# Mean and variance of the first eight sequences' x1 on ScalarE instead of VectorE

## The chip, the core and the metric

The kernel runs on one core of a Trainium2 chip (one of the chip's eight NeuronCores, with TensorE, VectorE, ScalarE, GpSimd and SyncE beside its 16 DMA engines). The metric is the device time of one execution in microseconds (us). In the profile's rows PE is TensorE's matmul, PEld its weight load, DVE is VectorE, ACT is ScalarE, POOL is GpSimd and SP is SyncE. A q behind an engine's name is its DMA queue.

## The reference

One transformer layer on 16 sequences of 128 tokens with 128 features: gated cross attention (16 heads of 8 features, no mask), then a gated mixture of 8 experts, of which only the last chosen expert (of the two best) leaves its result. The change touches the mean and variance inside the second layer norm.

```python
x = x + jnp.tanh(g_xattn[0]) * _L0_xattn_ref(_layernorm(x, axis=-1), ctx_1024, ctx_1024, ...)
x = x + jnp.tanh(g_ffn[0]) * _L0_ffn_ref(_layernorm(x, axis=-1), ...)

def _layernorm(x, axis=-1, eps=1e-05):
    m = jnp.mean(x, axis=axis, keepdims=True)
    v = jnp.var(x, axis=axis, keepdims=True)
    return (x - m) / jnp.sqrt(v + eps)

# _L0_ffn_ref: route on the normalised rows, then
for i in range(n_exp):
    wi = wf[:, i:i + 1]                       # weight of expert i, 0 where it isn't among the best two
    h = jax.nn.relu(xf * wi @ w1[i] + b1[i])
    y = h @ w2[i] + b2[i]
    out = jnp.where(wi > 0, y, out)
```

The value behind the first line is called x1 below. The second line needs mean and variance of each of its rows.

## The kernel before

Every engine has its own program, written out by hand in one order, and the engines meet by semaphores. After a front part (loads, first layer norm, projections of queries, keys and values) comes a software pipeline of 21 steps, `for n in range(STEPS)`, one loop for each of TensorE, ScalarE and VectorE. In step n the engines work on five sequences at once: the row maxima of the scores of sequence n (VectorE, `maxima(n, 0)` and `maxima(n, 1)`, line 710), the maxima turned and copied for sequence n-1, the exponentials of sequence n-3 (ScalarE, `exponent(s, 0)` and `exponent(s, 1)`, line 548), the product with the values for sequence n-4, and for sequence n-5 heads turned (`headsT`), output projection and the sum that gives x1 (`add_x`, line 850, which writes `routed`). VectorE's `weighted_heads` (lines 842 and 845) lies between.

Within a step TensorE's order is: first half of the shifted scores (line 1061), first half of the scores (line 1049), product with the values (1092), turned maxima (1097), turned heads (1100), the second halves of 1061 and 1049, then 1130 and 1134. The scores go to three PSUM pairs in rotation (`home`, `ahead`): a use of a pair waits until the use three before it has been read, by VectorE's maxima or by ScalarE's exponential.

Steps 2, 3, 6 and 7 hold pieces of the front part for sequences 8 to 15 (`FRONT_K`, `FRONT_Q`). In step 6 ScalarE writes `k_part` (`high("k", 3)`, line 503) and `xnT` behind its second exponential, and VectorE reads `k_part` in `take_rest` (line 663) before it goes on to `weighted_heads`. In step 7 the same is done for q, whose matmuls (lines 976 and 971) take the PSUM pair that `maxima(7, 0)` gives free.

The second layer norm and the routing go by groups of four sequences. In step n VectorE takes the statistics of x1 of sequence j = n-6: `moments(j)` (`bn_stats`, line 716) ahead of `maxima(n, 1)`, and `gather_moments(j)` (`bn_aggr`, line 720) behind it. In steps 9, 13 and 17 comes `second_veps(g)` (line 724, writes `veps`) behind them, which waits for the group's four sequences on semaphore `s_ag2` (x1_moments_ready). GpSimd raises it to the power -0.5 (`powers2`, line 406). Then VectorE does `choose(g)` in steps 10, 14 and 17, `weigh(g)` in 11, 15 and 18, and `to_places(g)` (lines 779 to 783, the last writes `rowpos`) in 11, 15 and 19. GpSimd also splits each sequence's maxima (`split_max`, lines 417 and 418) for TensorE's line 1097, and scatters the routed rows to memory (line 411).

After the loop the rows are read back by expert in 23 tiles, go through the expert's two matrices (lines 1148, 1157 and 1167), and GpSimd scatters each tile to the output (line 483).

Of the kernel before, what the change touches and what calls it, by code (L numbers as in the profile page):

```python
# [5 lines left out]
SEQS, QLEN, D = 16, 128, 128  # L6
# [41 lines left out]
def build(nc, io):  # L48
# [7 lines left out]
    with ExitStack() as ctx:  # L56
        def sb(name, shape, dt=fp32):
            return ctx.enter_context(nc.sbuf_tensor(name, shape, dt))
# [36 lines left out]
        stats2 = sb("stats2", [P, SEQS, 6])  # L95
        mv2 = sb("mv2", [P, SEQS, 2])
        veps2, rstd2 = sb("veps2", [P, SEQS]), sb("rstd2", [P, SEQS])
        xn = [sb(f"xn{u}", [P, CHUNK, D]) for u in range(RING)]
        xnT = [sb(f"xnT{u}", [P, CT]) for u in range(RING)]
        rest = {n: [sb(f"{n}_rest{u}", [P, CT]) for u in range(RING)] for n in "kq"}  # L100
# [116 lines left out]
        def wait(eng, s, value):  # L217
            if value > 0:
                eng.wait_ge(s, value)
# [12 lines left out]
        STEPS = SEQS + LAG_HT  # L232
        ACT_ROWS = 2
        FRONT_K, FRONT_Q, FRONT_G = {2: 2, 6: 3}, {3: 2, 7: 3}, {4: 2, 8: 3}
        CHOOSE, WEIGH, PLACE = {10: 0, 14: 1}, {11: 0, 15: 1}, {11: 0, 15: 1, 19: 2}

        def items(n):
# [32 lines left out]
        def group(g):  # L270
            return slice(g * GROUP, (g + 1) * GROUP)
# [215 lines left out]
        def _(act):  # L487
# [67 lines left out]
            def copy_max(m):  # L555
# [2 lines left out]
                    act.wait_ge(s_mrow[(m - 2) % 4], 16 * ((m - 2) // 4 + 1))  # L558
                A(nmaxT[m % 2][:, :], max_turned, ACT.Copy).then_inc(s_mtc, 1)

            for n in range(STEPS):
                q, m, s, v, h = items(n)
                if s is not None:
                    exponent(s, 0)
                if s is not None and n >= SEQS:
                    exponent(s, 1)
                if v is not None:
                    act.wait_ge(s_pv, v + 1)
                if m is not None:
                    act.wait_ge(s_mt, m + 1)  # L570
                if h is not None:
                    act.wait_ge(s_ht, h + 1)
                if v is not None:
                    wait(act, s_ott, v - 1)
                    A(oT[v % 2][:, :, :], pv_out, ACT.Copy).then_inc(s_ot, 1)  # L575
                if h is not None:
                    wait(act, s_wo, h)
                    A(headsT[:, :], heads_turned, ACT.Identity, bias=bv).then_inc(s_htc, 1)
                if m is not None:
                    copy_max(m)  # L580
                if m is not None and m < ACT_ROWS:
                    c, u = seq_of(m)
                    act.wait_ge(s_mtc, m + 1)
                    act.dma_start(qst[6:P:32, c, :, u], nmaxT[m % 2][:, :]).then_inc(s_mrow[m % 4], 16)
                if s is not None and n < SEQS:
                    exponent(s, 1)
                if n in FRONT_K:
                    high("k", FRONT_K[n])
                    turn_out(FRONT_K[n])
                if n in FRONT_Q:  # L590
                    high("q", FRONT_Q[n])
                    values(FRONT_Q[n])
                if n in CHOOSE:
                    gate_exp(CHOOSE[n])
                if n == 18:
                    gate_exp(2)
# [41 lines left out]
        def _(dve):  # L638
# [82 lines left out]

            def second_veps(g):
                dve.wait_ge(s_ag2, GROUP * (g + 1))
                V.tensor_scalar(veps2[:, group(g)], mv2[:, group(g), 1], EPS, None, ALU.add).then_inc(s_veps2, 1)

            GE = [P, GROUP, EXPERTS]

# [125 lines left out]
            for n in range(STEPS):  # L853
# [4 lines left out]
                    choose(CHOOSE[n])  # L858
                if n in WEIGH:
                    weigh(WEIGH[n])  # L860
                if 0 <= n - LAG_HT - 1 < SEQS:
                    moments(n - LAG_HT - 1)
                if q is not None:
                    maxima(q, 1)
                if n == 0:
                    first_gates()
                if 0 <= n - LAG_HT - 1 < SEQS:
                    gather_moments(n - LAG_HT - 1)
                if n in (9, 13, 17):
                    second_veps((n - 9) // GROUP)  # L870
# [365 lines left out]
```

## Time and profile before

| | |
|---|---|
| time, median of 3 runs | 176.56 us (176.2 to 176.66) |
| the profiled execution's own time | 174.79 us |
| its span | 173.0 us, so 1.79 us lie around the span |
| PE / PEld busy | 130.2 us (75%) / 103.2 us (60%) |
| DVE busy | 122.7 us (71%) |
| ACT busy | 95.2 us (55%) |
| POOL busy | 88.9 us (51%) |
| chain that ended last | POOL out L483 9%, PE pair L1157 5%, PE bank L1167 3% of the span |

The busy shares are averages over stages that have different limits: the loop runs from about 22 us to 104 us, the routing's last part to about 117 us, and the experts' stage to the end. The places that matter here lie between 42 and 90 us, steps 6 to 15 of the loop.

### The profile page before, as it was taken

What the parts mean: (1) busy time and instruction counts of PE and PEld (TensorE: products, weight loads), DVE (VectorE), ACT (ScalarE), POOL (GpSimd) and SP (SyncE); (2) the same over time, 40 slices, a digit from 0 to 9 for tenths busy, and PEclk for the clock granted to TensorE, in tenths of its full rate; (3) what the DMA queues carried; (4) which work ended last, traced back from release to release, by engine and by line L of the source; (5) the groups of instructions that cost most, each with busy time, mean ns of one, the idle gap of its engine ahead of it and who ended that gap; (6) DMA issues with size and microseconds to landing.
All of it is one profiled execution on the core that took longest, in us unless ns stands there. A gap on an engine that the chain in (4) does not pass through costs nothing. (4 is left out here: it accounts for less than half of the span.)

```text
span 173.0 us, 5194 instructions
## 1 busy us (share of the span) xinstructions
PE 130.2 (75%) x1655; PEld 103.2 (60%) x1655; DVE 122.7 (71%) x437; ACT 95.2 (55%) x236; POOL 88.9 (51%) x153
## 2 busy tenths in 40 slices
PE   7598839899999867687877630029978699999960
PEld 2147525677678645565655420029978599999950
DVE  5477995698869999999984788883234477667520
ACT  3055324677876756557557421536664677767620
POOL 8539878436343422383358026371028566656661
PEclk9999996999999999999789995555999999999995
DMA  4987898664446477966235001132323330010100
GB/s 116 294 233 204 219 208 185 180 154 112 122 108 165 110 212 212 330 193 227 67 108 169 17 2 34 36 92 79 72 53 85 95 97 22 26 44 30 34 0 0
DMA packets 18354, 20.53 MB, mean 119 GB/s; under 512 B 3012, under 2 KB 15815, under 8 KB 18132
## 3 DMA queue, kind: packets, MB, share of 16 engines
q1 hardware_dynamic: 16144, 16.95, 36.8%
q0 software_dynamic: 1248, 2.23, 3.9%
q10 hardware_dynamic: 936, 1.02, 1.9%
q8 instruction: 14, 0.23, 0.6%
q14 instruction: 12, 0.10, 0.2%
HBM read 10.88 MB, written 3.35 MB: 82 GB/s over the span
## 5 line engine op out<-in xcount | busy, mean ns | idle before, releaser
L710 DVE TENSOR_REDUCE smax<-pair 128x8 f32<-128x1024 f32 x32 | 38.7, 1216 | 1.2 <-PE pair L1049 1.1
L548 ACT ACTIVATE probs<-pair 128x1024 f32<-128x1024 f32 x32 | 32.2, 1012 | 7.5 <-PE pair L1061 6.7
L483 POOL DMA_INDIRECT out<-k_stack,token x23 | 23.2, 1008 | 24.0 <-DVE k_stack L932 12.7
L617 ACT ACTIVATE k_stack<-pair,q_stack 128x128 f32<-128x128 f32 x74 | 21.6, 367 | 14.6 <-PE pair L1157 13.3
L1157 PE MATMUL pair<-q_stack 128*128 128x128 f32 x184 | 26.0, 288 | 0.0
L1157 PEld LDWEIGHTS pair<-q_stack 128*128 128x128 f32 x184 | 24.1, 204 | 0.0
L411 POOL DMA_INDIRECT rows_dram<-routed,rowpos x16 | 16.0, 1002 | 14.2 <-DVE rowpos L783 10.8
L417 POOL CAST nmax<-smax 128x16 bf16<-128x16 f32 x16 | 3.1, 196 | 32.4 <-DVE smax L710 32.2
L1092 PE MATMUL bank<-probs,vall 128*18 128x128 f32 x512 | 18.7, 283 | 0.3 <-issue 0.3
L1167 PE MATMUL bank<-wexp,k_stack 128*128 x104 | 14.7, 287 | 0.7 <-issue 0.7
L1092 PEld LDWEIGHTS bank<-probs,vall 128*18 128x18 f32 x512 | 13.4, 100 | 2.9 <-issue 0.8
L915 DVE COPY q_stack<-wexp 128x516 f32 x18 | 7.8, 431 | 9.2 <-issue 8.4
L1049 PE MATMUL pair<-k_stack,q_stack 64*128 64x128 bf16 x256 | 12.3, 218 | 2.5 <-ACT probs L548 1.8
L1167 PEld LDWEIGHTS bank<-wexp,k_stack 128*128 128x128 f32 x104 | 13.5, 203 | 0.9 <-issue 0.9
L575 ACT ACTIVATE oT<-bank 128x256 f32<-128x256 f32 x16 | 6.1, 384 | 13.8 <-PE bank L1100 11.9
L605 ACT ACTIVATE q_stack<-q_stack 128x128 f32<-128x128 f32 x23 | 11.4, 499 | 4.2 <-DMA q_stack<-rows_dram 3.7
L1061 PE MATMUL pair<-q_stack,k_stack 64*128 64x128 bf16 x256 | 12.8, 226 | 0.2 <-DVE smax L710 0.2
L1167 PE MATMUL pair<-wexp,k_stack 128*128 x80 | 10.9, 279 | 2.4 <-ACT k_stack L617 2.4
L1167 PEld LDWEIGHTS pair<-wexp,k_stack 128*128 128x128 f32 x80 | 9.7, 192 | 3.0 <-issue 3.0
L1148 PE MATMUL pair<-first_pack,q_stack 128*128 128x128 f32 x23 | 6.8, 297 | 5.5 <-ACT q_stack L605 5.1
L1049 PEld LDWEIGHTS pair<-k_stack,q_stack 64*128 64x128 bf16 x256 | 8.0, 94 | 4.8 <-ACT probs L548 3.0
L1130 PE MATMUL bank<-first_pack,oT 128*128 128x128 f32 x32 | 6.6, 287 | 5.5 <-DVE rowpos L783 2.3
(166 smaller groups left out, 260.9 us busy)
## 6 DMA issues: line engine op xcount, KB each, us to landing
wexp<-in_wexp SPq DMA_DIRECT2D x8, 514.0 KB
k_stack<-k_part SPq DMA_DIRECT2D x24, 128.0 KB, 2.9
q_stack<-q_part SPq DMA_DIRECT2D x24, 128.0 KB, 2.7
q_stack<-rows_dram SPq DMA_DIRECT2D x23, 72.0 KB, 1.9
x<-in_x SPq DMA_DIRECT2D x4, 256.0 KB, 7.9
ctxT<-in_ctxT SPq DMA_DIRECT2D x3, 256.0 KB, 5.3
q_stack<-in_zeros SPq DMA_DIRECT2D x6, 128.0 KB, 3.7
rows_dram<-late_pack SPq DMA_DIRECT2D x1, 576.0 KB, 6.0
```

The lines of the kernel that those rows point to most:

```text
L411: pool.indirect_dma_start(rows_dram, bass.IndirectOffsetOnAxis(ap=rowpos[:, t:t + 1], axis=0), routed[:, t, :], None).then_inc(s_scat if t ...
L483: pool.indirect_dma_start(io["out"], bass.IndirectOffsetOnAxis(ap=token[:, t:t + 1].bitcast(u32), axis=0), result[t], None, bounds_check=T ...
L548: A(probs[s % 2][:, t].rearrange("p h g q -> p (h g q)"), pairs[home["shifted", s, t]][:, :], ACT.Exp, scale=HD ** -0.5).then_inc(s_exp, 1)
L605: A(scaled[t % R], rows[t][:, 0:D], ACT.Identity, bias=rows[t][:, SHIFT_AT:SHIFT_AT + 1], scale=rows[t][:, SCALE_AT:SCALE_AT + 1]).then_in ...
L617: ins = A(hidT[t % R][:, c, :], bank[1 + t % 2][:, c * P:(c + 1) * P], ACT.Relu, bias=w1cur[t % R][:, HID + c:HID + c + 1])
L710: V.reduce_max(smax[q % 2][:, :, CHUNK * t:CHUNK * (t + 1)], pairs[home["score", q, t]][:, :].rearrange("p (h g k) -> p h g k", h=2, g=CHU ...
L915: V.tensor_copy(w1cur[t % R], wexp[:, ds(e, 1), HC * D:WROW].rearrange("p a w -> p (a w)")).then_inc(s_w1, 1)
L1049: ins = M(out[:, at:at + P], qst[rows64(hp), c, g, u], kst[rows64(hp), c, g, u], start=True, stop=True)
L1061: ins = M(out[:, at:at + P], kst[rows64(hp), c, g, u], qst[rows64(hp), c, g, u], start=True, stop=True)
L1092: ins = M(pv_out[32 * j:32 * j + VZ, half, :], vall[:, v, CHUNK * half + j, VZ * r:VZ * (r + 1)], probs[v % 2][:, half, r, j, :], start=r ...
L1157: ins = M(out, w1cur[t % R][:, c * P:(c + 1) * P], rowsT[t % R], start=True, stop=True)
L1167: ins = M(out_place(t), hidT[t % R][:, c, :], wexp[:, ds(e, 1), c * D:(c + 1) * D].rearrange("p a d -> p (a d)"), start=c == 0, stop=c == ...
```

## The change

For sequences 0 to 7 (`ACT_MOMENTS = 2 * GROUP`) ScalarE takes mean and variance in two passes over the 128 features. The first is `Identity` with scale 1/128, whose accumulator gives the mean. The second is `Square` of (mean - x), whose accumulator gives 128 times the variance. The pass results themselves go to a scratch tile, `apart_from_mean`. The second pass waits for the first on `s_st2`, and each sequence's first pass waits for the one before on `s_ag2`. VectorE's `bn_stats` and `bn_aggr` remain for sequences 8 to 15, and `second_veps` of groups 0 and 1 also divides by 128 in its one instruction.

```diff
+        apart_from_mean = sb("apart_from_mean", [P, D])
+        ACT_MOMENTS = 2 * GROUP
 # ScalarE
+            def moments(j):
+                act.wait_ge(s_x1, j + 1)
+                wait(act, s_ag2, j)
+                A(apart_from_mean[:, :], routed[:, j, 0:D], ACT.Identity, scale=1.0 / D, accum_out=mv2[:, j, 0:1]).then_inc(s_st2, 1)
+                act.wait_ge(s_st2, j + 1)
+                A(apart_from_mean[:, :], routed[:, j, 0:D], ACT.Square, bias=mv2[:, j, 0:1], scale=-1.0,
+                  accum_out=mv2[:, j, 1:2]).then_inc(s_ag2, 1)
...
                 if s is not None and n < SEQS:
                     exponent(s, 1)
+                if 0 <= n - LAG_HT - 1 < ACT_MOMENTS:
+                    moments(n - LAG_HT - 1)
                 if n in FRONT_K:
                     high("k", FRONT_K[n])
 # VectorE
             def second_veps(g):
                 dve.wait_ge(s_ag2, GROUP * (g + 1))
-                V.tensor_scalar(veps2[:, group(g)], mv2[:, group(g), 1], EPS, None, ALU.add).then_inc(s_veps2, 1)
+                if GROUP * (g + 1) <= ACT_MOMENTS:
+                    V.tensor_scalar(veps2[:, group(g)], mv2[:, group(g), 1], 1.0 / D, EPS, ALU.mult, ALU.add).then_inc(s_veps2, 1)
+                else:
+                    V.tensor_scalar(veps2[:, group(g)], mv2[:, group(g), 1], EPS, None, ALU.add).then_inc(s_veps2, 1)
...
-                if 0 <= n - LAG_HT - 1 < SEQS:
+                if ACT_MOMENTS <= n - LAG_HT - 1 < SEQS:
                     moments(n - LAG_HT - 1)
                 if q is not None:
                     maxima(q, 1)
...
-                if 0 <= n - LAG_HT - 1 < SEQS:
+                if ACT_MOMENTS <= n - LAG_HT - 1 < SEQS:
                     gather_moments(n - LAG_HT - 1)
```

Two places show where the instructions go. The first is ScalarE's program in step 6, from the copy of the maxima to the first exponential of step 7, before the change:

```order
L559 ACTIVATE nmaxT<-bank 32x128 [waits max_rows_stored_3,max_rows_stored_1]
L548 ACTIVATE probs<-pair 128x1024 [waits shifted_halves_ready]
L503 ACTIVATE k_part<-pair,first_pack 128x512 [waits k_stack_1_filled,k_projected]
L513 ACTIVATE xnT<-pair 128x512 [waits x_gate_ready,xn_transposed]
L548 ACTIVATE probs<-pair 128x1024 [waits shifted_halves_ready,pv_done]
```

And the same place in the changed kernel, whose own line numbers are up to 13 higher here:

```order
L561 ACTIVATE nmaxT<-bank 32x128 [waits max_rows_stored_3,max_rows_stored_1]
L550 ACTIVATE probs<-pair 128x1024 [waits shifted_halves_ready]
L567 ACTIVATE apart_from_mean,mv<-routed 128x128 [waits x1_ready]
L569 ACTIVATE apart_from_mean,mv<-routed,mv 128x128 [waits x1_stats_ready]
L505 ACTIVATE k_part<-pair,first_pack 128x512 [waits k_stack_1_filled,k_projected]
L515 ACTIVATE xnT<-pair 128x512 [waits x_gate_ready,xn_transposed]
```

The two passes now stand between the step's second exponential and `k_part`. In the other seven steps they also stand right behind the second exponential.

The second place is VectorE's program in step 9, from the first half of the maxima to the sum that gives x1, before the change:

```order
L710 TENSOR_REDUCE smax<-pair 128x2x4 [waits score_halves_ready,max_split]
L716 BN_STATS stats<-routed 128x6 [waits x1_ready]
L710 TENSOR_REDUCE smax<-pair 128x2x4 [waits score_halves_ready]
L720 BN_AGGR mv<-stats 128x2 [waits x1_stats_ready]
L724 TENSOR_SCALAR veps<-mv 128x4 [waits x1_moments_ready]
L842 RECIPROCAL rsum<-bank 128x16 [waits output_projected,pv_transposed]
```

And in the changed kernel:

```order
L723 TENSOR_REDUCE smax<-pair 128x2x4 [waits score_halves_ready,max_split]
L723 TENSOR_REDUCE smax<-pair 128x2x4 [waits score_halves_ready]
L738 TENSOR_SCALAR veps<-mv 128x4 [waits x1_moments_ready]
L858 RECIPROCAL rsum<-bank 128x16 [waits output_projected,pv_transposed]
```

Both instructions on the statistics are gone, and `veps` keeps its place and its wait, which is now signalled by ScalarE. Step 13 has the same order.

## Rows read from the trace of the kernel before

**Rows 1.** The page: busy time, share of the span and instructions of each engine.
```profile
PE 130.2 (75%) x1655; PEld 103.2 (60%) x1655; DVE 122.7 (71%) x437; ACT 95.2 (55%) x236; POOL 88.9 (51%) x153
```

**Rows 2.** Windows: PE, PEld, DVE, ACT, POOL busy, clock, DMA.
```profile
42.70:51.30 8.60, 8.24 (x142) 6.15 (x140) 6.25 (x14) 6.86 (x15) 4.11 (x9) 1.00 0.42 111
58.20:76.70 18.50, 14.06 (x297) 10.14 (x301) 17.83 (x62) 10.68 (x21) 7.37 (x14) 1.00 0.77 230
76.70:89.10 12.40, 9.51 (x179) 7.03 (x179) 11.76 (x52) 8.28 (x16) 5.34 (x10) 0.86 0.49 149
```

**Rows 3.** Timeline of VectorE, step 10: start, us, engine, line, operation, [idle before].
```profile
62.21 0.29 DVE L716 BATCH_NORM_STATS2 stats<-routed 128x6 f32<-128x128 f32 x1
62.42 1.21 DVE L710 TENSOR_REDUCE smax<-pair 128x8 f32<-128x1024 f32 x1
63.55 0.17 DVE L720 BATCH_NORM_AGGREGATE mv<-stats 128x2 f32<-128x6 f32 x1
63.63 0.23 DVE L842 RECIPROCAL rsum<-bank 128x16 f32<-128x16 f32 x1
```

**Rows 4.** Groups of ScalarE by form: count, busy us, mean ns, idle before.
```profile
L611 ACT ACTIVATE q_stack<-pair 128x128 f32<-128x128 f32 x23 | 6.4, 280 | 1.2 <-PE pair L1148 1.0
L578 ACT ACTIVATE headsT<-bank,first_pack 128x128 f32<-128x128 f32 x16 | 5.8, 363 | 2.0 <-PE bank L1100 2.0
L535 ACT ACTIVATE gates<-row_pack 128x2 f32<-128x2 f32 x1 | 0.2, 203 | 0.0
```

**Rows 5.** Timeline of all engines, step 6.
```profile
43.07 1.12 PE L962 MATMUL pair<-ctxT,first_pack 128*128 128x512 f32 x2
...
43.56 1.00 ACT L548 ACTIVATE probs<-pair 128x1024 f32<-128x1024 f32 x1
...
44.46 0.66 ACT L503 ACTIVATE k_part<-pair,first_pack 128x512 bf16<-128x512 f32 x1
...
45.16 0.75 DVE L663 SCALAR_TENSOR_TENSOR k_rest<-pair,first_pack,k_part 128x512 f32<-128x512 f32 x1 [0.66 <-ACT k_part L503]
```

**Rows 6.** Timelines of TensorE, ScalarE and VectorE, step 7.
```profile
47.85 1.16 PE L976 MATMUL pair<-value_pack,ctxT 128*128 128x128 f32 x8 [0.36 <-DVE smax L710]
...
49.91 0.69 ACT L503 ACTIVATE q_part<-pair,first_pack 128x512 bf16<-128x512 f32 x1 [1.12 <-PE pair L971]
...
50.62 0.75 DVE L663 SCALAR_TENSOR_TENSOR q_rest<-pair,first_pack,q_part 128x512 f32<-128x512 f32 x1 [1.42 <-ACT q_part L503]
```

**Rows 7.** Timelines of TensorE, ScalarE and VectorE, step 9.
```profile
56.42 0.39 PE L1049 MATMUL pair<-k_stack,q_stack 64*128 64x128 bf16 x8
...
57.12 1.96 ACT L548 ACTIVATE probs<-pair 128x1024 f32<-128x1024 f32 x2
60.03 0.38 ACT L575 ACTIVATE oT<-bank 128x256 f32<-128x256 f32 x1 [0.96 <-PE bank L1100]
...
56.85 1.23 DVE L710 TENSOR_REDUCE smax<-pair 128x8 f32<-128x1024 f32 x1
...
58.20 0.17 DVE L724 TENSOR_SCALAR veps<-mv 128x4 f32<-128x4 f32 x1
```

**Rows 8.** Timelines of TensorE, ScalarE and VectorE, steps 13 and 14.
```profile
73.90 0.23 PE L1097 MATMUL bank<-half_pack,nmax 128*32 128x128 bf16 x1 [0.17 <-POOL nmax L418]
...
75.69 0.40 PE L1061 MATMUL pair<-q_stack,k_stack 64*128 64x128 bf16 x8
...
75.25 1.00 ACT L548 ACTIVATE probs<-pair 128x1024 f32<-128x1024 f32 x1
77.13 1.02 ACT L548 ACTIVATE probs<-pair 128x1024 f32<-128x1024 f32 x1 [0.89 <-PE pair L1061]
...
76.72 0.17 DVE L724 TENSOR_SCALAR veps<-mv 128x4 f32<-128x4 f32 x1
```

**Rows 9.** Timeline of TensorE, step 16, and waits of VectorE, 51 to 89.3 us.
```profile
89.39 0.41 PE L1130 MATMUL bank<-first_pack,oT 128*128 128x128 f32 x2 [1.27 <-DVE rowpos L783]
...
DVE q_rest L663 <- ACT q_part L503: 1.4, 1, 1.4
```

## The prediction

> **What bounds the kernel now.** I read the engines' shares first, then stretches of the loop, then the timelines at the places where an instruction is added, removed or newly waited for. Over the span the two busiest are PE with 130.2 us and DVE with 122.7 us, and ACT stands at 95.2 us [rows 1]. An average says little here, so the reader should look at the stretches. Between 58.2 and 76.7 us (steps 9 to 13) DVE is busy 17.83 of 18.50 us, and between 76.7 and 89.1 us 11.76 of 12.40 us. ACT is busy 10.68 and 8.28 us in the same stretches [rows 2]. From 51 to 89.3 us DVE has a single wait that is put down to another engine, the 1.42 us before `q_rest`, which ended at 50.62 us [rows 9]. So from step 8 to step 15 DVE is busy almost without a break. What it does there sets the time of the loop, and TensorE waits for it at 89.39 us, where the loop's tail begins [rows 9]. All of that tail, the scatter, the tables and the experts' stage hang on this point, so I take a shift at 77 us as a shift of the end.
>
> Before 51 us it is different. In step 6 and 7 DVE is busy only 6.25 of 8.60 us and waits for ACT and TensorE [rows 2]. There a DVE instruction less is worth nothing, and an ACT instruction more can be on the path.
>
> **What is removed.** In step 10 DVE works without a break, so start to start distances show the price of the two removed instructions: `bn_stats` at 62.21 us, the next instruction at 62.42 us, so 0.21 us, and `bn_aggr` at 63.55 us, the next at 63.63 us, so 0.08 us [rows 3]. That is 0.29 us a sequence, less than the 0.29 and 0.17 us that the rows give as durations, since neighbours overlap. For eight sequences it would be 8 x 0.29 = 2.3 us if DVE bound everywhere.
>
> **What is added, its price.** No ACT pass with an accumulator stands in the trace. The nearest rows are ACT's instructions on 128x128 elements: 280 ns for a plain copy, 363 ns with one per-partition operand (bias) [rows 4]. The first pass has a constant scale only and takes the copy's 0.28 us. The second has the mean as its bias and takes 0.36 us. Between them lies the wait for the first's own signal, for which I take 0.04 us. What reading out the accumulator costs, a for each pass, is unknown. It can be nothing, and the shortest ACT instruction of the trace, on 128x2 elements, takes 203 ns [rows 4], so a lies between 0 and 0.20 us. A read-out moves one number a partition and has little but the pipeline's end to wait for, so I take the middle, 0.10 us. The two passes then take 0.28 + 0.04 + 0.36 + 2a = 0.68 + 2a until the result is signalled, 0.88 us at the middle. ACT's next instruction can start about 0.09 us before the end of the one ahead (the exponential starts at 43.56 us, takes 1.00 us, and `k_part` starts at 44.46 us, 0.10 us before its end [rows 5]), so on ACT a sequence occupies 0.59 + 2a = 0.79 us.
>
> **Step 6, the pass in front of k_part.** `k_part` started at 44.46 us right behind the exponential. Its matmul had begun at 43.07 us and was 1.12 us long, so it was done at 44.19 us and ACT's order was what ended the wait. DVE idled 0.66 us for `k_part` until 45.16 us [rows 5]. The passes stand in between, so `k_part` and `k_rest` come 0.59 + 2a later: **+0.79 us**. The removed `bn_stats` and `bn_aggr` lay ahead of this wait and give back nothing. What is queued behind `k_rest` on DVE is `weighted_heads`, x1 and the maxima of step 7.
>
> **Step 7 and 8.** TensorE's matmuls for q wait for the maxima of step 7, 0.36 us at 47.85 us, `q_part` on ACT waits 1.12 us for those matmuls, and DVE waits 1.42 us for `q_part` [rows 6]. This ring goes from DVE through TensorE and ACT back to DVE, so the 0.79 us goes round it undiminished, and the 0.29 us removed on DVE ends in the wait for `q_part`: **0**. ACT's passes in this step, 0.79 us, fit into the 1.12 us. In step 8 the passes stand before an ACT wait as well. DVE saves 0.29 us there, but in step 9 it meets TensorE: the second scores started at 56.42 us and were done at 56.81 us, and the second maxima began at 56.85 us [rows 7]. TensorE had worked back to back up to them, so DVE's saving of step 8 and of step 9's `bn_stats` is waiting time again: **0**.
>
> **Step 9, the new wait.** `veps` ran at 58.20 us, and for this DVE now needs ACT's variance. ACT's two exponentials in one row start at 57.12 us and take 1.96 us together, so the first (step 9's second) hands over at about 57.12 + 0.90 = 58.02 us [rows 7]. The passes end at 58.02 + 0.68 + 2a, and with 0.04 us for the signal `veps` starts at 58.74 + 2a, **+0.54 + 2a = +0.74 us**. Queued behind it on DVE are `weighted_heads`, which TensorE's line 1100 waits for, x1, and the maxima of step 10. ACT itself has room: the second of the two exponentials comes 0.79 us later and the idle time ahead of `oT` at 60.03 us is 0.96 us [rows 7].
>
> **Steps 10 to 12.** DVE is the bound there, so the removed instructions count: 0.29 us in steps 10 and 11, and in step 12 `bn_stats` before the second maxima, 0.21 us. Up to the second maxima of step 12 that is **-0.79 us**. ACT's extra work falls into its idle time (10.68 busy of 18.50 us [rows 2]).
>
> **Step 13, the second new wait.** The second maxima of step 12 go through GpSimd to TensorE's line 1097, at 73.90 us with an idle time that GpSimd's `nmax` ended. From there the chain runs through line 1100 and `oT` to ACT's second exponential at 75.25 us [rows 8]. It hands over at 75.25 + 0.90 = 76.15 us, the passes and the signal add 0.72 + 2a, so against the old clock `veps` comes at 76.87 + 2a instead of 76.72 us [rows 8]: **+0.15 + 2a = +0.35 us**. The savings of steps 12 and 13 behind the maxima vanish in this wait. After step 13 VectorE takes the statistics itself, and nothing more changes.
>
> **The sum** is 0.79 + 0.74 - 0.79 + 0.35 = +1.1 us at the middle (0.49 + 6a with unrounded steps, so from +0.5 us at a = 0 to +1.7 us at a = 0.20). On the profiled execution: 174.79 + 1.1 = 175.9 us. The median of the runs shown is 1.77 us above that execution, which is the same program, so I put the shift on the median: 176.56 + 1.1 = 177.7 us.
>
> **A rule weighed against the trace.** By the rows ACT needs 0.28 and 0.36 us and more for what costs DVE 0.29 us. The Trainium skill, Perfetto Trace Analysis, section Identifying the Most-Contended Engine, says to optimise the engine with the highest occupancy and to judge TensorE by its weight loads. By that rule DVE (71%) is the one here, since PEld has 60%, and taking 2.3 us off it should give about 174.2 us. The trace bears it out between 58.2 and 89.1 us only.
>
> **The rivals.**
>
> First, the saving comes through: DVE is the bound almost everywhere from step 8, and the waits on ACT turn out short. This needs `veps` not to wait, that is ACT's second exponential some 0.7 us earlier against DVE than it is. Without the waits of steps 9 and 13 and with step 6 free, 8 x 0.29 = 2.3 us come off: 174.2 us. With the step 6 term kept it is 176.56 + 0.79 - 1.7 = 175.6 us. For it speaks ACT's idle share [rows 2]. Against it: `veps` has the exponential ahead of it in ACT's own order, and that ended after DVE had arrived at 58.20 us. I give it 14 in 100.
>
> Second, nothing measurable: a is near 0 and one of the waits, most likely that of step 13, is covered because DVE's gain of steps 10 to 12 doesn't reach the exponential. Then 0.49 - 0.15 = +0.3 us: 176.9 us. 20 in 100.
>
> Third, more than the sum. ACT idled 0.89 us before the exponential at 77.13 us, although its matmuls ran from 75.69 us for 0.40 us [rows 8]. If what it lacked there stands in front of the passes, `veps` of step 13 is later by that much too: 1.1 + 0.9 = +2.0 us, 178.6 us. The same comes from a read-out of 0.25 us, above my bound. Against it speaks that it happened once in these steps. 12 in 100.
>
> That leaves 54 in 100 for the forecast, 177.1 to 178.3 us.
>
> **How the numbers follow.** About 0.3% (0.5 us) can be told from no change. The forecast's lower end, +0.5 us, lies at this mark, so of its 54 some 5 go to the middle. Slower: 49 + 12 + 3 of the second rival = 64. Same: 17 + 5 = 22, and 14 are faster. The range leaves out the first rival's gain and the far side of the third: 176.1 to 178.8 us.
>
> **What would show it.** Rows of ACT on `apart_from_mean`, 16 of them, about 0.28 and 0.36 us, with or without a read-out row. DVE idle before `k_rest` about 1.5 us instead of 0.66 us, idle before `veps` of about 1 us in steps 9 and 13, put down to ACT. No shift before 44 us, +0.8 us at `q_rest`, +1.5 us at step 10's first maxima, +0.7 us at the last maxima of step 12 and +1.1 us from step 14 to the end. It is wrong if `k_rest` doesn't move, if `veps` doesn't wait, or if a shift at 77 us is not there at the end.

## The result, and the profile after

The changed kernel takes 178.84 us (median of 12 runs, 176.66 to 181.4) beside 176.08 us for the kernel before (12 runs). The ratio is 1.0133, with a 95% interval from 1.0086 to 1.0181: slower, by 1.5 us at the interval's lower end. Times in this document are medians of all runs and ratios compare the fast runs alone, since some executions of either kernel show a lower granted clock and take longer. The profiled execution of the changed kernel has a span of 177.0 us, against 173.0 us.

The page's first lines of the changed kernel, to be held against [rows 1]:

```profile
span 177.0 us, 5217 instructions
PE 135.0 (76%) x1655; PEld 106.2 (60%) x1655; DVE 120.6 (68%) x421; ACT 101.6 (57%) x268; POOL 88.3 (50%) x153
```

DVE lost 16 instructions and 2.1 us of busy time, ACT gained 32 rows and 6.4 us. For two instructions of DVE there are four rows on ACT, as the tile of the pass results shows (count; ns shortest/median/longest, first and last start):

```profile
L567 ACT ACTIVATE apart_from_mean<-routed x8: 292/292/302, 45.2 to 78.0; 128x128 f32<-128x128 f32 x8
L567 ACT ACTIVATION_READ_ACCUMULATOR apart_from_mean<-routed x8: 185/185/192, 45.4 to 78.2; 128x1 f32 x8
L569 ACT ACTIVATE apart_from_mean<-routed,mv x8: 401/402/403, 45.6 to 78.4; 128x128 f32<-128x128 f32 x8
L569 ACT ACTIVATION_READ_ACCUMULATOR apart_from_mean<-routed,mv x8: 185/186/187, 45.9 to 78.7; 128x1 f32 x8
...
  DVE veps L738: 1.4, 2
```

The last row says who waited for them: `veps`, twice, 1.4 us together.

**Step 6.** Timeline of ScalarE in the changed kernel (start, us, engine, line, operation, idle before):

```profile
44.31 1.00 ACT L550 ACTIVATE probs<-pair 128x1024 f32<-128x1024 f32 x1
45.22 0.29 ACT L567 ACTIVATE apart_from_mean<-routed 128x128 f32<-128x128 f32 x1
45.42 0.18 ACT L567 ACTIVATION_READ_ACCUMULATOR apart_from_mean<-routed 128x1 f32 x1
45.64 0.40 ACT L569 ACTIVATE apart_from_mean<-routed,mv 128x128 f32<-128x128 f32 x1
45.94 0.19 ACT L569 ACTIVATION_READ_ACCUMULATOR apart_from_mean<-routed,mv 128x1 f32 x1
46.04 0.67 ACT L505 ACTIVATE k_part<-pair,first_pack 128x512 bf16<-128x512 f32 x1
```

The pair occupies ACT from 45.22 to 46.04 us, 0.82 us. The timeline of VectorE, at the two ends of the stretch that is compared below (the second maxima of step 5 and the `veps` of steps 9 and 13):

```profile
40.39 1.23 DVE L723 TENSOR_REDUCE smax<-pair 128x8 f32<-128x1024 f32 x1 [0.53 <-PE pair L1065]
...
46.74 0.75 DVE L676 SCALAR_TENSOR_TENSOR k_rest<-pair,first_pack,k_part 128x512 f32<-128x512 f32 x1 [1.57 <-ACT k_part L505]
...
52.21 0.75 DVE L676 SCALAR_TENSOR_TENSOR q_rest<-pair,first_pack,q_part 128x512 f32<-128x512 f32 x1 [1.70 <-ACT q_part L505]
...
60.55 0.17 DVE L738 TENSOR_SCALAR veps<-mv 128x4 f32<-128x4 f32 x1 [0.89 <-ACT apart_from_mean L569]
...
72.63 2.35 DVE L723 TENSOR_REDUCE smax<-pair 128x8 f32<-128x1024 f32 x2
...
77.13 1.22 DVE L723 TENSOR_REDUCE smax<-pair 128x8 f32<-128x1024 f32 x1 [0.26 <-PE pair L1065]
...
78.91 0.17 DVE L738 TENSOR_SCALAR veps<-mv 128x4 f32<-128x4 f32 x1 [0.55 <-ACT apart_from_mean L569]
```

In the kernel before, the same stretch begins at the second maxima of step 5, and holds this pair of maxima in step 12 (timeline of VectorE):

```profile
39.63 1.23 DVE L710 TENSOR_REDUCE smax<-pair 128x8 f32<-128x1024 f32 x1 [0.52 <-PE pair L1049]
...
72.08 1.21 DVE L710 TENSOR_REDUCE smax<-pair 128x8 f32<-128x1024 f32 x1
```

The stretch ends at TensorE's instruction of step 16 that stood at 89.39 us [rows 9], in the changed kernel here (timeline of TensorE):

```profile
91.58 0.41 PE L1146 MATMUL bank<-first_pack,oT 128*128 128x128 f32 x2 [1.27 <-DVE rowpos L799]
```

Measured from the second maxima of step 5, which no part of the change reaches, the comparison is free of what the front part happened to take (0.76 us more here). The granted clock is not the same in the two stretches: in the changed kernel it is 0.50 from 69 to 71 us (step 11), where the kernel before has 1.00. **The whole stretch took 49.76 us before and 51.19 us after, +1.43 us.** Start to start:

| from, to | before | after | difference | forecast |
|---|---|---|---|---|
| second maxima of step 5, `k_rest` | 5.53 | 6.35 | +0.82 | +0.79 |
| `k_rest`, `q_rest` | 5.46 | 5.47 | +0.01 | 0 |
| `q_rest`, `veps` of step 9 | 7.58 | 8.34 | +0.76 | +0.74 |
| `veps`, second maxima of step 12 | 13.88 | 13.21 | -0.67 | -0.79 |
| those maxima, `veps` of step 13 | 4.64 | 5.15 | +0.51 | +0.35 |
| `veps` of step 13, line 1130 of step 16 | 12.67 | 12.67 | 0 | 0 |

(The second maxima of step 12 are at 73.76 us in the changed kernel; the row above holds both, and its end less the 1.22 us of one is that start.)

The two spans differ by 4.0 us: 0.76 us of it lies ahead of the stretch, 1.43 us in it, and the rest behind it, where the change has no instruction. Much of that rest is the granted clock. Windows of 5 us (PE, PEld, DVE, ACT, POOL busy, clock, DMA share, GB/s), of the changed kernel:

```profile
140.00:145.00 5.00, 5.00 (x32) 5.00 (x32) 2.59 (x8) 2.45 (x10) 2.01 (x5) 0.66 0.38 99
```

The kernel before:

```profile
140.00:145.00 5.00, 5.00 (x47) 5.00 (x46) 3.53 (x11) 3.63 (x14) 3.13 (x6) 1.00 0.28 74
```

TensorE is busy for the full 5 us in both and issues 32 matmuls in one and 47 in the other; 0.66 is a mean of its two levels. Whether this belongs to the change had to be tested.

### The profile page after: what moved, and what is told of

The parts are those of the page before. It is cut to its first block and busy times, and to the rows that moved or that the text cites. A ratio compares the mean times of both kernels' runs of the same rounds, so it can differ in the third digit from the quotient of the medians.

```text
span 177.0 us, 5217 instructions
## 1 busy us (share of the span) xinstructions
PE 135.0 (76%) x1655; PEld 106.2 (60%) x1655; DVE 120.6 (68%) x421; ACT 101.6 (57%) x268; POOL 88.3 (50%) x153
## 5 line engine op out<-in xcount | busy, mean ns | idle before, releaser
L1173 PE MATMUL pair<-q_stack 128*128 128x128 f32 x184 | 26.8, 294 | 0.0
L1173 PEld LDWEIGHTS pair<-q_stack 128*128 128x128 f32 x184 | 24.8, 209 | 0.0
L1183 PE MATMUL bank<-wexp,k_stack 128*128 x104 | 15.2, 294 | 1.1 <-issue 1.1
L1065 PE MATMUL pair<-k_stack,q_stack 64*128 64x128 bf16 x256 | 13.2, 229 | 2.6 <-ACT probs L550 1.5
L1183 PEld LDWEIGHTS bank<-wexp,k_stack 128*128 128x128 f32 x104 | 14.1, 210 | 1.3 <-issue 1.3
L1065 PEld LDWEIGHTS pair<-k_stack,q_stack 64*128 64x128 bf16 x256 | 8.6, 99 | 5.0 <-ACT probs L550 2.8
L1077 PEld LDWEIGHTS pair<-q_stack,k_stack 64*128 64x128 bf16 x256 | 7.9, 99 | 4.7 <-issue 1.9
```

The costliest lines, as they stand in the source:

```text
L1065: ins = M(out[:, at:at + P], qst[rows64(hp), c, g, u], kst[rows64(hp), c, g, u], start=True, stop=True)
L1077: ins = M(out[:, at:at + P], kst[rows64(hp), c, g, u], qst[rows64(hp), c, g, u], start=True, stop=True)
L1173: ins = M(out, w1cur[t % R][:, c * P:(c + 1) * P], rowsT[t % R], start=True, stop=True)
L1183: ins = M(out_place(t), hidT[t % R][:, c, :], wexp[:, ds(e, 1), c * D:(c + 1) * D].rearrange("p a d -> p (a d)"), start=c == 0, stop=c == ...
```

## The experiments

All stand beside the kernel before. Where a stretch is named it is the one above, 49.76 us in the kernel before. Two theories stood at the start. **A:** the loss is the forecast's three waits in the loop, and what lies behind the stretch is chance of the execution. **B:** the change also costs 1.8 us in the experts' stage.

**The change once more**, no edit.

> The changed kernel once more, unchanged. From the first scores' reading in step 5 (second maxima) to TensorE's line 1146 in step 16 the first traces show 49.76 us before and 51.19 us after, +1.43 us, and the rest of the longer span (0.76 us ahead of step 5, 1.8 us in the experts' stage) goes with TensorE's granted clock. Theory A (only the three places of the loop are the change's, the clock is chance of the execution): this stretch is 51.2 us again within 0.2 us, the experts' stage from line 1146 to the end differs from the first trace by a microsecond or more either way, and the ratio to before comes out at 1.007 to 1.011. Theory B (the shift moves the low clock into the experts' stage for good): that stage is again 1.8 us longer than before's and the ratio is 1.012 to 1.016.

180.16 us beside 177.74 us, ratio 1.0101 [1.0058, 1.0143]. The stretch is 51.28 us (+1.52). The four pieces up to `veps` of step 9 and from it to that of step 13 are 6.35, 5.46, 8.35 and 18.45 us (6.35, 5.47, 8.34 and 18.36 in the first trace): the loop's loss repeats, and with a granted clock of 1.00 from 60 to 90 us, so the low clock of the first trace in step 11 cost nothing. But what stands in step 13 is not the same (timeline of VectorE):

```profile
78.94 1.22 DVE L723 TENSOR_REDUCE smax<-pair 128x8 f32<-128x1024 f32 x1 [0.99 <-PE pair L1065]
...
80.08 0.16 DVE L738 TENSOR_SCALAR veps<-mv 128x4 f32<-128x4 f32 x1
```

`veps` does not wait here. The time lies in 0.99 us of pause before the second maxima instead of 0.26 us, and ACT's last read-out row, from 79.79 us for 0.19 us, ends while those maxima run. Behind the stretch this execution takes 86.4 us, the changed kernel's first trace 85.4 us and the first trace of the kernel before 83.6 us, so here neither theory is decided.

**The passes behind k_part in step 6.** In step 6 alone they stand behind `k_part` and `xnT`.

```diff
-                if 0 <= n - LAG_HT - 1 < ACT_MOMENTS:
+                if n not in FRONT_K and 0 <= n - LAG_HT - 1 < ACT_MOMENTS:
                     moments(n - LAG_HT - 1)
                 if n in FRONT_K:
                     high("k", FRONT_K[n])
                     turn_out(FRONT_K[n])
+                    if 0 <= n - LAG_HT - 1 < ACT_MOMENTS:
+                        moments(n - LAG_HT - 1)
```

> In step 6 alone ScalarE's two passes stand behind k_part and xnT instead of ahead of them. If the order ahead of k_part is the cause of the first term, DVE's idle time before k_rest falls from 1.57 us to about 0.7 us, and the stretch from step 5's second maxima to line 1146 in step 16 is 0.6 to 0.8 us shorter than the changed kernel's 51.19 us: 50.4 to 50.6 us. Rival (the passes' time is on ScalarE's path wherever they stand in step 6): 51.0 to 51.3 us.

178.83 us, ratio 0.9994 [0.9939, 1.0049]. The first piece is 5.53 us again, as before, and `k_rest` waits half as long (timeline of VectorE):

```profile
45.80 0.75 DVE L678 SCALAR_TENSOR_TENSOR k_rest<-pair,first_pack,k_part 128x512 f32<-128x512 f32 x1 [0.75 <-ACT k_part L505]
```

The stretch is 50.46 us. The order on ACT in step 6 alone cost 0.82 us.

**`veps` of steps 9 and 13 behind x1.** VectorE's instruction stands at the end of its step, so that `weighted_heads` and `add_x` do not queue behind its wait.

```diff
-                if n in (9, 13, 17):
+                if n in (17,):
                     second_veps((n - 9) // GROUP)
...
                 if n in PLACE:
                     to_places(PLACE[n])
+                if n in (9, 13):
+                    second_veps((n - 9) // GROUP)
```

> In steps 9 and 13 second_veps stands behind the sum that gives x1 instead of ahead of weighted_heads. If the two waits on ScalarE's variance are the cause of the terms of steps 9 and 13, they are gone from DVE's waits but for 0.2 us, 0.6 to 0.7 us come off in step 9 and 0.7 to 0.8 us in step 13, and the stretch is 49.6 to 49.9 us, about that of the kernel before. Rival (the loop is then held by ScalarE's longer steps, since every step has 0.95 us more of it): 50.6 us or more.

178.82 us, ratio 1.0064 [1.0009, 1.0119]. The stretch is 50.71 us: 0.48 us less than in the changed kernel's first trace. That is not the expected 49.6 to 49.9 us but inside the rival's range. The waits on ACT are gone (timeline of VectorE, steps 9 and 13):

```profile
59.83 0.35 DVE L866 SCALAR_TENSOR_TENSOR routed<-bank,gates,x 128x136 f32<-128x136 f32 x1
60.31 0.17 DVE L738 TENSOR_SCALAR veps<-mv 128x4 f32<-128x4 f32 x1
...
76.95 1.22 DVE L723 TENSOR_REDUCE smax<-pair 128x8 f32<-128x1024 f32 x1 [0.98 <-PE pair L1067]
```

From `q_rest` to the second maxima of step 12 it takes 20.88 us instead of 21.55 us, so the move in step 9 gave 0.67 us, as expected, and ScalarE's longer steps do not hold the loop there. Step 13 gave none: DVE idles 0.98 us before its second maxima, where the first trace of the changed kernel has 0.26 us. From the second maxima of step 12 to the end of the stretch this kernel takes 18.01 us, the changed kernel 17.82 and 17.91 us. More on this pause below.

**Both moves.**

> Both moves together. Theory: the stretch is 48.8 to 49.2 us, some 0.7 us below the kernel before's 49.76 us, which is what the removal on VectorE in steps 10 to 13 is worth, and the ratio to before is 0.993 to 0.998. Rival (ScalarE's longer steps hold the loop): 49.8 us or more, and no gain against before.

176.19 us (6 runs), ratio 0.987 [0.9799, 0.9941]. The stretch is 49.17 us, as expected, 2.02 us less than in the changed kernel and 0.59 us less than in the kernel before; the ratio is lower than the 0.993 to 0.998 expected. The pause is 0.26 us in this trace, and from the second maxima of step 12 to the end it takes 17.29 us: 0.53 us less than the changed kernel's first trace, which has the same pause, and no less than the kernel before (17.31 us). So the whole gain over the kernel before lies ahead of step 13.

**The kernel before, twice more**, no edit: the second for its trace alone.

> The kernel before, unchanged, for its trace. In the first traces the stretch between the first matmuls to a pair at the line of the down products (127.82 us) and the second such (136.35 us) is 8.53 us before, and 9.13 to 9.35 us in the five traces of kernels with passes on ScalarE; from there to the end of the span it is 36.65 us before and 38.2 to 38.4 us in the five. Theory A (these differences are the change's): they come out within 0.15 us of 8.53 and 36.65 again. Theory B (chance of one execution, which was fast for this kernel, 174.79 us against a median of 176 to 178): 36.65 becomes some 38 us. The loop's stretch from the second maxima of step 5 to line 1130 in step 16 is 49.76 us again, within 0.1 us, in both.

> The same once more, for a third trace of the kernel before: as for the one ahead of it.

The first gave 177.12 us, ratio 0.9981 [0.9932, 1.003], so for one and the same kernel the interval is some 0.5% to either side. Its stretch is 51.4 us, not the 49.76 us expected, and has 1.6 us more than the first trace, all of it in the piece between the two `veps` (20.15 instead of 18.52 us), where the granted clock falls (0.66 between 70 and 75 us, with the same 5 us at 1.00 in the first trace). The second has a span of 177.0 us and a stretch of 49.77 us. Its experts' stage answers theory B (windows of 5 us of this execution of the kernel before):

```profile
140.00:145.00 5.00, 5.00 (x35) 5.00 (x34) 2.43 (x8) 2.55 (x9) 1.82 (x5) 0.72 0.38 98
```

The kernel before shows the low clock here too, 35 matmuls instead of 47, and from TensorE's second group of line 1167 that writes a `pair` (136.35 us in the first trace) to the end it takes 38.23 us, against 36.65 us in its own first trace and 38.28 us in the changed kernel. The 8.53 us between the first and the second such group, too, belong to that one execution: the kernel before has 9.37 and 9.35 us in its other two traces, the changed kernel 9.18 and 9.34 us. So neither the low clock at 140 us nor the longer piece ahead of it needs the change. How often the low clock comes is another matter, taken up under the sum below.

**The passes alone.** ScalarE makes the passes into a tile of its own (`mv_act`), which nobody reads; VectorE keeps its statistics and waits for nothing new.

```diff
+        apart_from_mean, mv_act = sb("apart_from_mean", [P, D]), sb("mv_act", [P, SEQS, 2])
+        s_first_pass, s_second_pass = sem("first_pass_done"), sem("second_pass_done")
...
+            def moments(j):
+                act.wait_ge(s_x1, j + 1)
+                wait(act, s_second_pass, j)
+                A(apart_from_mean[:, :], routed[:, j, 0:D], ACT.Identity, scale=1.0 / D, accum_out=mv_act[:, j, 0:1]).then_inc(s_first_pass, 1)
+                act.wait_ge(s_first_pass, j + 1)
+                A(apart_from_mean[:, :], routed[:, j, 0:D], ACT.Square, bias=mv_act[:, j, 0:1], scale=-1.0,
+                  accum_out=mv_act[:, j, 1:2]).then_inc(s_second_pass, 1)
...
+                if 0 <= n - LAG_HT - 1 < 2 * GROUP:
+                    moments(n - LAG_HT - 1)
```

> The kernel before with ScalarE's passes added into tiles that nobody reads; VectorE keeps all its statistics and waits for nothing new. Theory (only the passes in front of k_part are on a path, the seven other pairs fall into ScalarE's idle time): DVE waits 0.66 + 0.82 = 1.5 us for k_rest, and the loop's stretch is 49.76 + 0.82 = 50.6 us, at most 50.8. Rival (every pair of passes costs something, so the loop's other terms come from ScalarE's load): 51.2 us or more.

179.4 us (6 runs), ratio 1.0131 [1.0046, 1.0217]. The stretch is 50.63 us, +0.87 us, of which 0.82 us stand in the first piece (6.35 us); the pieces behind it are 5.47, 7.57, 18.56 and 12.68 us, those of the kernel before. So the other seven pairs of passes cost next to nothing by themselves, and the wait of step 9 comes from `veps` needing them; in step 13 this kernel lacks the pause as well as the wait, so it can't tell the two apart. In this trace the clock at 140 us is 1.00, and the last part takes 36.64 us, with all of the passes made. The group-to-group piece named in the expectation below is 9.35 us here and 9.36 us with the removal alone, as in the kernel before.

**The removal alone.** Mean 0 and variance 1 stand in for the first eight sequences' statistics. This leaves that computation out; there are no passes. It was run twice.

```diff
+            V.memset(mv2[:, 0:2 * GROUP, 0], 0.0)
+            order.after(V.memset(mv2[:, 0:2 * GROUP, 1], 1.0))
...
-                if 0 <= n - LAG_HT - 1 < SEQS:
+                if 2 * GROUP <= n - LAG_HT - 1 < SEQS:
                     moments(n - LAG_HT - 1)
```

> The kernel before without the sixteen instructions on the statistics of the first eight sequences on VectorE, and no passes on ScalarE: mean 0 and variance 1 are written once at the start in their place, so the second layer norm of these sequences is left out. Theory (VectorE is the bound in steps 10 to 13 and not in steps 6 to 9): the loop's stretch is 49.76 - 0.8 - 0.1 to 0.4 = 48.6 to 48.9 us. Rival by occupancy (VectorE is the bound everywhere): 49.76 - 2.3 = 47.5 us. If the longer pauses in the experts' stage come from VectorE's shorter program, that stage's 8.53 us become 9.1 us or more here and stay 8.5 us with the passes alone.

> Constants (mean 0, variance 1) stand in place of the statistics of the first eight sequences, so this leaves out that computation, and ScalarE makes no passes. The gain of VectorE's removal by itself: if the removed 2.3 us of VectorE were all on the path, 47.5 us for the stretch from the second maxima of step 5 to oT of step 16; by my theory only those of steps 10 to 13 and a little of step 9 count, 48.6 to 48.9 us in an execution whose granted clock is full in the loop. 49.7 if nothing counts.

The times are 176.91 us, ratio 0.9948 [0.9889, 1.0008], and 176.76 us (6 runs), ratio 0.9893 [0.9797, 0.9988]. Both traces have the low clock in places between 70 and 85 us, as the second trace of the kernel before has, so the stretch (50.9 and 50.81 us) can't be held against 49.76 us. Ahead of that both say the same: up to `k_rest` 5.52 us and on to `q_rest` 5.47 us, no gain, and from `q_rest` to `veps` of step 9 7.37 instead of 7.58 us, so 0.21 us for the instructions removed by then. From that `veps` to the second maxima of step 12 they take 13.21 and 13.20 us instead of 13.88 us, the same as the changed kernel with its passes (13.21 us). So steps 10 to 12 give 0.67 us, and the passes take nothing of it. What step 13 gives is hidden by the low clock.

**Only sequences 4 to 7**, with `veps` of group 1 behind x1. **Sequences 4 to 9**, which adds steps 14 and 15. And **both moves once more**. The edit of the first against the changed kernel, at its core (the second has `range(4, 10)`; ScalarE has semaphores of its own, and a group with sequences of both kinds gets two instructions on `veps`):

```diff
-        ACT_MOMENTS = 2 * GROUP
+        ACT_MOMENTS = range(4, 8)
...
-                if 0 <= n - LAG_HT - 1 < ACT_MOMENTS:
+                if n - LAG_HT - 1 in ACT_MOMENTS:
                     moments(n - LAG_HT - 1)
...
-                if n in (9, 13, 17):
+                if n in (9, 17):
                     second_veps((n - 9) // GROUP)
...
+                if n == 13:
+                    second_veps((n - 9) // GROUP)
```

> Only sequences 4 to 7 take their statistics on ScalarE; sequences 0 to 3 stay with VectorE, and the instruction on veps that waits for ScalarE stands behind the copies into x1 in step 13. The stretch from the second maxima of step 5 to oT of step 16 is read (49.76 us in the kernel before, 51.19 in the changed one, 49.17 with both moves). My theory: ScalarE's passes for sequences 4 to 7 lie where ScalarE has room, the six steps 10 to 12 are shorter on VectorE only for those sequences whose statistics left it, step 6 and step 9 are as in the kernel before. All of the gain comes from steps 10 to 13: 49.1 to 49.3 us, a time about 0.3% below the kernel before. Rival (no gain from any removal): 49.8 or more.

> The statistics of sequences 4 to 9 on ScalarE, those of 0 to 3 and 10 to 15 on VectorE; each instruction on veps stands where its wait is over. Two more pairs of bn_stats and bn_aggr (0.29 us each) leave VectorE in steps 14 and 15. My theory: where VectorE is what the others wait for and ScalarE's passes have time, the full removal is the gain: 48.5 to 48.8 us for the stretch from the second maxima of step 5 to oT of step 16, some 0.6 us below group_1 alone, a time about 0.6% below the kernel before. Rival: in steps 14 and 15 ScalarE's own chain decides (as in step 13), so that the two added sequences give nothing: 49.1 to 49.3 us. Second rival: they cost 0.8 us each there as in step 6: 50 us or more.

> The kernel with both moves once more, beside the two others on the same chip. If its 49.17 us for the stretch from the second maxima of step 5 to oT of step 16 belongs to the kernel, it is 49.1 to 49.3 again; if the VectorE pause of 1 us ahead of the second maxima of step 13, which three other executions showed, comes by chance, it may be 49.9 here. Ratio to the kernel before by the loop alone: 0.997.

| | time, us | ratio | stretch, us | pause before the second maxima of step 13, us |
|---|---|---|---|---|
| sequences 4 to 7 | 178.48 | 0.9933 [0.9863, 1.0004] | 51.51 | 2.00 |
| sequences 4 to 9 | 178.63 | 0.9953 [0.9889, 1.0018] | 49.34 | 0.97 |
| both moves again | 177.78 | 0.9984 [0.9927, 1.0042] | 49.90 | 0.98 |
| kernel before, run beside them | 178.95 | | | |

Both moves again ended at the value that was named for the case that the pause comes by chance, 49.90 us: the pieces up to `veps` of step 9 are those of the first trace of both moves to 0.01 us, and the piece from there to `veps` of step 13 is 18.54 instead of 17.81 us. So the 0.59 us gain of that first trace is one of two values that the same program takes, and the ratio does not repeat either. Sequences 4 to 9, with the same pause, is 0.56 us shorter than both moves again. Of this, 0.45 us lie behind `veps` of step 13 (11.58 instead of 12.03 us), where two pairs of `bn_stats` and `bn_aggr` are worth 0.58 us; the line of TensorE that ends the stretch waits for ACT's `oT` there and no longer for VectorE. The other 0.11 us lie ahead, where sequences 0 to 3 stayed on VectorE. The expected 48.5 to 48.8 us was not reached and the value is at the first rival's 49.1 to 49.3 us; less the 0.71 us by which this pause exceeds one of 0.26 us it would be 48.6 us (an estimate). The 11.58 us speak against that rival. Sequences 4 to 7 had the low clock in step 13 (mean 0.83 from 70 to 80 us) and a pause of 2.00 us; up to `veps` of step 9 it is 18.57 us, the value of the kernel before, as expected, and from there to the second maxima of step 12 it is 13.23 us (13.22 us with sequences 4 to 9) instead of 13.88 us, so the gain of steps 10 to 12 is there. The expected 49.1 to 49.3 us were missed by what follows: the low clock, the pause and 0.46 us of waiting for ACT before `veps`. No ratio of the three excludes 1.

## Why the prediction was right

The direction was right, and so were the mechanisms of steps 6 and 9, which make 1.6 us of loss; step 13 fits in one of two traces. The sum of the loop was 0.3 to 0.4 us too small, 1.1 us forecast and 1.43 and 1.52 us in two traces. The whole time moved by more: 1.1 us forecast, 2.3 and 1.8 us by the two ratios, and the median of 178.84 us stands at the upper end of the stated range (178.8 us), not at the 177.7 us forecast. Point by point:

**The price of the passes.** Between the passes' first start and ACT's next instruction 0.79 us were forecast and 0.82 us measured. The read-out is a row of its own of 0.185 us, of which the overlap hides part. The bare passes were 0.292 and 0.402 us against the rows' 0.28 and 0.36 us, so without read-outs the pair would occupy 0.29 + 0.04 + 0.40 - 0.09 = 0.64 us, and the other 0.18 us are a = 0.09 us for each read-out, near the 0.10 us that was taken. That it came near is luck: the choice of the middle had no row behind it. The Trainium skill, ScalarE: Activation LUTs, section What ACT_TABLE_LOAD costs, gives an instruction with immediate scale and bias as 186 ns and 0.833 ns an element, and about 280 ns where the bias is a pointer. By it 128 elements take an estimated 293 and 387 ns. The first agrees with the trace's 292 ns, the second is 15 ns below its 402 ns.

**Step 6.** +0.82 us for +0.79 us. The wait of `k_rest` went from 0.66 us [rows 5] to 1.57 us. It is undone by moving the passes behind `k_part`, and it comes back in the kernel with the passes alone. Cause shown.

**Steps 7 and 8.** Nothing, as forecast. The wait before `q_rest` grew from 1.42 to 1.70 us, which is where the 0.29 us removed on DVE went. `q_part`'s idle time on ACT fell from 1.12 us [rows 6] to 0.45 us, which is where the passes of step 7 went.

**Step 9.** +0.76 us for +0.74 us. DVE waits 0.89 us for ACT's variance. With `veps` behind x1 it starts 8.33 us behind `q_rest`, no earlier than ACT lets it, but nothing is queued behind its wait but the maxima of step 10. Cause shown: three kernels with that move take 20.88 to 20.90 us from `q_rest` to the second maxima of step 12, three without it 21.55 to 21.57 us.

**Steps 10 to 12.** -0.67 us for -0.79 us. Of the missing 0.12 us, 0.07 us stand in one instruction, the product in `to_places` (line 781 before, 797 after). Timeline of VectorE, the changed kernel:

```profile
71.37 0.93 DVE L797 TENSOR_TENSOR hit<-hit,chosenb 128x32 f32<-128x32 f32 x1
```

It took 0.86 us in all three traces of the kernel before and 0.87 us with the passes alone, but 0.93 us with the removal alone and 0.92 or 0.93 us in every other kernel without the pairs of `bn_stats` and `bn_aggr`. So it goes with what left VectorE and not with the passes. Why was not tested.

**Step 13.** +0.51 us for +0.35 us, the term that was mis-sized, and in part luck. The forecast let the chain from the second maxima of step 12 to ACT's second exponential take its old time, 3.17 us (72.08 to 75.25 us). It took 3.28 us (73.76 to 77.04 us). The row of `veps` then shows 0.55 us of waiting, on top of the 0.26 us pause before the maxima. In the second trace of the same program the piece is +0.60 us (5.24 us) without any wait for ACT: the pause is 0.99 us, and the prediction knew no pause on VectorE. A `veps` that does not wait was one of its own signs of being wrong. Wait and pause cover each other. With a pause of 0.26 us the wait is the loss, since taking it away gives 0.53 us. With one of 0.98 us taking it away gives nothing. What the prediction had right is that the savings of steps 12 and 13 behind the maxima vanish there.

**The sum and the median.** The loop gives 0.8 to 0.9% of the time. The two ratios say 1.3% and 1.0%, with intervals that begin at 0.9% and 0.6%. What the first ratio has beyond the loop, 0.9 us, the prediction put at nothing, and it is not explained. A candidate is the low clock at 140 us, with its 1.6 us. The last part takes about 38.2 us with it and 36.6 us without. Of the four traces whose kernel keeps all of VectorE's statistics (three of the kernel before and the passes alone) one has the long part, and of the ten others nine. So the change may make it more frequent; with one execution a trace this is a hint and not shown.

**The rivals.** The saving did not come through, and neither did 174.2 us for VectorE as the busiest engine: the kernel with the removal alone, which pays nothing on ScalarE, has a ratio of 0.989 to 0.995 instead of the 0.987 that 2.3 us would give, though the lower interval does reach there. The rows say it more sharply: up to the second maxima of step 12 the price of 0.29 us a pair would give 1.95 us (six pairs and one `bn_stats`), and both of its traces have 0.88 or 0.89 us, 0.67 us of it behind `veps` of step 9, at a granted clock of 1.00 but for the last 0.3 us of one of them. The third rival named a gap in front of ACT's exponential, 0.89 us at 77.13 us [rows 8]. In the changed kernel it is not there, and the passes of step 13 were not late by it; a pause that looks similar stands in the same step on VectorE instead.

## What to carry to other kernels

Before moving work off the busiest engine, look at where the receiving engine's next waited-for instruction stands: the same pair of passes cost nothing in seven steps as long as nobody waited for its result, and 0.82 us in the one where it came ahead of `k_part`. A consumer whose producer moves to another engine needs a new place in its own order, behind the work that doesn't depend on it. Even with both repaired the saving that was left was 0.6 us at best, and one program gave the ratios 0.987 and 0.998. So the gain should be priced only from the steps in which the relieved engine has no wait (here 10 to 12, which gave 0.67 us, and 14 and 15, which gave 0.45 us), before any of it is built. A wait that is taken away pays only if no other one lies beneath it, as step 13 shows.

## What the runs showed of the hardware

**The accumulator's read-out is an instruction.** ACTIVATION_READ_ACCUMULATOR, 185 ns on 128x1 elements, follows each pass; it costs the engine about 0.09 us net, worked out above.

**A pause of recurring sizes in step 13.** The second maxima of step 13 start late although their matmuls are done by the rows. In the second trace of both moves (timelines of TensorE and VectorE):

```profile
72.98 0.39 PE L1069 MATMUL pair<-k_stack,q_stack 64*128 64x128 bf16 x8
...
74.89 0.40 PE L1069 MATMUL pair<-k_stack,q_stack 64*128 64x128 bf16 x8 [0.38 <-issue]
```
```profile
74.58 1.22 DVE L725 TENSOR_REDUCE smax<-pair 128x8 f32<-128x1024 f32 x1 [0.98 <-PE pair L1069]
```

The matmuls whose result these maxima read ended at 73.37 us, the maxima ahead of it at about 73.60 us. In the first trace of both moves the same pause is 0.26 us. It is 0.26 us in two traces, 0.97 to 1.00 us in five, and 1.9 to 2.0 us in three with the granted clock low there: all ten are of kernels whose step 13 has no `bn_stats` on VectorE. With `bn_stats` in place VectorE has no such pause at full clock (two traces of the kernel before and the passes alone), and 1.56 us in the one trace of the kernel before with the low clock. In the first two of these ACT idles 0.89 and 0.91 us in that step in front of an exponential whose matmuls were done too; with the passes alone it does not. The profile names only the matmul that had ended. The 0.26 us are what the removal uncovers: the maxima then start 3.36 or 3.37 us behind those of step 12, against 3.29 us in the kernel before and 3.33 us with the passes alone, where `bn_stats` fills the time. With the longer pause it is 4.08 to 4.10 us, so the other 0.7 us are a real delay, and it differs between executions of one program (0.26 and 0.98 us with both moves, 0.26 and 0.99 us in the changed kernel). No run took it apart, so the cause stays open. It decides 0.7 us of the stretch wherever `veps` doesn't wait anyway, as much as the change's own terms.

**The clock within one program.** The stretch of 49.76 us took 51.4 us in another execution of the same kernel where the granted clock fell in steps 12 and 13: it is 0.50, the 1.2 GHz level, from 71 to 74 us. In all four traces with a low clock there the second maxima of step 13 start 4.9 to 5.1 us behind those of step 12, against 3.3 to 4.1 us in the ten others. The fall of the changed kernel's first trace, 0.50 from 69 to 71 us in step 11, cost nothing: from `veps` of step 9 to the second maxima of step 12 it is 13.21 us, as in the second trace at 1.00. So a low clock costs more in one place than in another; why was not tested. A comparison of one trace with another has to be made between anchors on both sides of the change, with the clock of each window beside it.
